# A vision tower on one core: the order of ScalarE's copies at the start of attention, and a filler product moved ahead of tile 1's scores

## The chip, the core and the metric

The kernel runs on one core of a Trainium2 chip. The metric is the device time of one execution in microseconds. TensorE is the matmul engine (PE in the profile, PEld its weight loads), VectorE is DVE, ScalarE is ACT, GpSimd is POOL, and SyncE (SP) issues most transfers. SPq and ACTq are the DMA instructions that SP and ACT issue.

## What is computed

32 images of 96 x 96 pixels are cut into 36 patches each, embedded to 256 numbers per patch, and two leading tokens are put ahead of them (38 tokens per image). One block follows: attention with 16 heads of 16 numbers, and a mixture of experts with a rotation and a gate. Cut to what matters here:

```python
x  = layernorm(h)
q  = layernorm(heads(x @ Wq.T), gq, bq)      # 16 heads of 16 numbers
k  = layernorm(heads(x @ Wk.T), gk, bk)
v  = heads(x @ Wv.T)
p  = softmax(where(causal, q @ k.T, -1e30))  # per image and head, 38 x 38
h  = h + heads_joined(p @ v) @ Wo.T + bo
...
h  = h + ffn(layernorm(h))                   # top 2 of 8 experts, matrix exponentials, gate
```

## The kernel before

The 32 images are worked on in NT = 11 tiles of three images, that is 114 tokens. Each engine has its own instruction stream, written out by hand; streams wait for one another with counting semaphores, and each stream keeps its order. Stages: embedding, the QKV products (`qkv_step`, once per tile), attention (`attn_step`, once per tile), top 2 and generators' powers, a loop over 25 slots of experts, and the rotation with the gate.

**The way of queries and keys.** After a tile's QKV product GpSimd scales its heads (`norm(t)`, L474). TensorE transposes them (`turn_qk(t)`, L1433). ScalarE copies the transposed heads out of PSUM into a staging tile with gain and bias, three activations (`keep_qk(t)`, L624 and L629; the trace calls this tile patch_sb, whose space it uses). It then waits for its own copies and issues the DMA that writes them to memory (L634, `qk_rows`). SP waits for that write and loads the tile back in another layout in six DMAs (`load_qk(t)`, L372 for queries, L373 for keys), and TensorE's `scores(t)` waits for all six. The staging tile has two slots, the loaded tile three. SP also loads the values of two tiles at a time in six DMAs (`load_v(t)`, L364). Its order is the load for tile 2, `load_v(2)`, then for t from 3 on `load_qk(t)`, and after each even t `load_v(t)`.

**A step of attention on TensorE**, `attn_step(t)`: `scores(t + 1)` (L1442 and L1445, two halves into two banks), `turn_probs(t)` (six transposes, L1458), from t = 2 on `output(t - 2)` (L1487), `values(t)` (L1471), `turn_att(t - 1)` (L1367) and `turn_qk(t + 5)`. There are two exceptions at the start. `turn_qk(4)` stands ahead of the steps, and `turn_qk(5)` stands in step 1 behind `scores(2)` and ahead of `turn_probs(1)`. `busy(1)`, in step 0 behind `scores(1)`, multiplies constants by constants (L1493, 512 columns) into bank 6; nothing reads the result.

**The same step on ScalarE**: `keep_pT(t)` copies the transposed probabilities out of PSUM (L645 and L647), `exp_half(t + 1)` twice (L639), `keep_attT(t - 1)` (L653), `keep_qk(t + 5)`. In step 0 it has `keep_qk(4)` and `keep_qk(5)`, one behind the other. `values(t)` waits for `keep_pT(t)`, and `turn_probs(t)` waits for both halves of `exp_half(t)`.

**VectorE** subtracts the maxima of the scores (`shift(t)`, L971 and L973, two halves). `scores(t + 1)` writes into the banks that `shift(t)` frees, `exp_half(t)` works on what `shift(t)` wrote.

**The end of the QKV stage.** ScalarE's `qkv_step(t)` copies the product and squares it (L604, L606). VectorE sums the squares (L913), after tile 10 sets the variances (L922), and ScalarE takes their root (`root(2)`, L618), loads the table for Exp (L678) and starts on `exp_half(0)`. The second half of `scores(0)` waits for the squares of tile 10, whose bank it needs.

Of the kernel before, what the change touches and what calls it, by code (L numbers as in the profile page):

```python
# [60 lines left out]
def vit_kernel(nc, patches, w_tok, w_qkv, w_o, w_pre, w1, w2, b2, gens, gens_t,  # L61
# [6 lines left out]
    with ctx:  # L68
# [181 lines left out]
        def col(c):  # L250
            return col_sb[:, c:c + 1]
# [33 lines left out]
        def attn_tiles(step):  # L285

            for t in range(NT):
                step(t, t % 2)

        def stage(t):  # L290
            return stage_sb[:, t % 2 * 2 * QKW:(t % 2 + 1) * 2 * QKW].rearrange("p (h c) -> p h c", h=2)
# [13 lines left out]
        def turn_bank(t):  # L305
            return bank[3 if t in (1, 3, 5) else 2]
# [4 lines left out]
        def ahead(t, n):  # L311
            return t + n < NT

        def behind(t, n):
            return t >= n
# [267 lines left out]
        def _(act):  # L583
# [16 lines left out]
            def qkv_step(t, s):  # L600
                if t == 6:
                    act.wait_ge(rstd1, 2)
                act.wait_ge(qk_made, t + 1)
                nc.scalar.activation(qk_sb[0:T, ds(t * 2 * D, 2 * D)], bank[4 + s][0:T, :], ACT.Copy, scale=r1_sb[0:T, ds(t, 1)])  # L604
                act.wait_ge(ss_set_cr, t + 1)
                nc.scalar.activation(sq_sb[0:T, s * 2 * D:(s + 1) * 2 * D], bank[4 + s][0:T, :], ACT.Square,  # L606
                                     scale=r1_sb[0:T, ds(t, 1)]).then_inc(qk_squared_cr, 1)
# [7 lines left out]
            def root(n):  # L615
                a, b = LOT[n] * 2 * NH, LOT[n + 1] * 2 * NH
                act.wait_ge(var_set, n + 1)
                nc.scalar.activation(newton_sb[0:T, a:b], ss_sb[0:T, a:b], ACT.Sqrt).then_inc(root_set, 1)  # L618

            def keep_qk(t):  # L620
                act.wait_ge(qk_turned, t + 1)
                if t >= 2:
                    act.wait_ge(d_stage[t % 2], 16 * (t // 2))
                nc.scalar.activation(stage(t)[:, :, 0:T], turn_bank(t)[:, 0:2 * T].rearrange("p (h m) -> p h m", h=2), ACT.Identity,  # L624
                                     scale=col(C_GQ), bias=col(C_BQ))
                src = turn_bank(t)[:, 2 * T:4 * T].rearrange("p (h i m) -> p h i m", h=2, i=IPT)
                dst = stage(t)[:, :, T:QKW].rearrange("p h (i a m) -> p h i a m", i=IPT, a=2)
                for a in range(2):
                    last = nc.scalar.activation(dst[:, :, :, a, :], src, ACT.Identity, scale=col(C_GK + a), bias=col(C_BK + a))  # L629
                last.then_inc(stage_set, 1)  # L630
                act.wait_ge(stage_set, t + 1)
                if t >= QRING:
                    act.wait_ge(d_qk[t % QRING], 96 * (t // QRING))
                act.dma_start(qk_dram[t % QRING].rearrange("(h p) c -> p h c", h=2), stage(t)).then_inc(d_stage[t % 2], 16)  # L634

            def exp_half(t, s, hf):
                act.wait_ge(shifted_cr, 2 * t + hf + 3)
                p = p_sb[0:T, s * CH + hf * CH // 2:s * CH + (hf + 1) * CH // 2]
                nc.scalar.activation(p, p, ACT.Exp).then_inc(probs_set, 1)  # L639

            def keep_pT(t):
                act.wait_ge(p_turned, 2 * t + 1)
                if behind(t, 1):
                    act.wait_ge(pv_made, t)
                nc.scalar.activation(pT_sb[0:T, 0:4 * T], bank[0][0:T, 0:4 * T], ACT.Copy).then_inc(pT_kept, 1)  # L645
                act.wait_ge(p_turned, 2 * t + 2)
                nc.scalar.activation(pT_sb[0:T, 4 * T:6 * T], bank[1][0:T, 0:2 * T], ACT.Copy).then_inc(pT_kept, 1)  # L647

            def keep_attT(t):
                act.wait_ge(att_turned, t + 1)  # L650
                if behind(t, 1):
                    act.wait_ge(wo_made, t)
                nc.scalar.activation(attT_sb[:, :], att_bank(t), ACT.Copy).then_inc(attT_kept, 1)  # L653

            def attn_step(t, s):
                keep_pT(t)
                if ahead(t, 1):
                    exp_half(t + 1, 1 - s, 0)
                    exp_half(t + 1, 1 - s, 1)
                if behind(t, 1) and ahead(t, 1):  # L660
                    keep_attT(t - 1)
                if t == 0:
                    keep_qk(4)
                if ahead(t, 5):
                    keep_qk(t + 5)

            for t in range(NT):
                if t in (6, 7):
                    keep_qk(t - 6)
                if t in (9, 10):  # L670
                    keep_qk(t - 7)
                qkv_step(t, t % 2)
                if t == 1:
                    root(0)
                if t == 4:
                    root(1)
            root(2)
            nc.scalar.activation(al_sb[:, 78:79], con_sb[:, K_ZERO:K_ZERO + 1], ACT.Exp)  # L678
            exp_half(0, 0, 0)
# [660 lines left out]
        def _(pe):  # L1340
# [84 lines left out]
            def turn_qk(t):  # L1425
                pe.wait_ge(qkn_set, t + 1)
                if t >= 6:
                    pe.wait_ge(stage_set, t)
                elif t >= 2:
                    pe.wait_ge(stage_set, t - 1)  # L1430
                for n in range(4):
                    at = t % 2 * 2 * D + n * 128
                    last = nc.tensor.transpose(turn_bank(t)[:, n * T:(n + 1) * T], qn_sb[0:T, at:at + 128], identT)  # L1433
                last.then_inc(qk_turned, 1)
# [3 lines left out]
            def scores(t, halves=(0, 1)):  # L1438
                pe.wait_ge(d_qk[t % QRING], 96 * (t // QRING + 1))
                for hf in halves:  # L1440
                    pe.wait_ge(shifted_cr, 2 * t + hf + 1)
                    nc.tensor.matmul(bank[5 - hf][0:T, 0:CH // 2], idb_sb[0:T, :], mask8, start=True, stop=False, skip_group_check=True)  # L1442
                    for n in range(4):
                        q0, k0 = (t % QRING * NH // 2 + 4 * hf + n) * T, t % QRING * CH + (4 * hf + n) * 2 * SEQ
                        last = nc.tensor.matmul(bank[5 - hf][0:T, n * 2 * SEQ:(n + 1) * 2 * SEQ], qd_sb[0:96, q0:q0 + T],  # L1445
                                                kc_sb[0:96, k0:k0 + 2 * SEQ], start=False, stop=True, skip_group_check=True)
                    last.then_inc(scored, 1)

            def turn_probs(t, s):
                pe.wait_ge(probs_set, 2 * t + 2)  # L1450
                if behind(t, 1):
                    pe.wait_ge(pT_kept, 2 * t)
                for n in range(6):
                    if n == 4 and behind(t, 2):
                        pe.wait_ge(attT_kept, t - 1)
                    w = (IPT if n < 5 else 1) * SEQ
                    p0 = s * CH + n * IPT * SEQ
                    last = nc.tensor.transpose(bank[n // 4][0:w, n % 4 * T:(n % 4 + 1) * T], p_sb[0:T, p0:p0 + w], identT)  # L1458
                    if n in (3, 5):
                        last.then_inc(p_turned, 1)  # L1460
# [15 lines left out]
            def turn_att(t, s):  # L1476
                pe.wait_ge(att_set, t + 1)
                if behind(t, 1):
                    pe.wait_ge(attT_kept, t)
                turn_two(att_bank(t), att_sb[0:T, s * D:(s + 1) * D]).then_inc(att_turned, 1)  # L1480
# [10 lines left out]
            def busy(n):  # L1491
                for k in range(n):
                    nc.tensor.matmul(bank[6][:, :], ident, con_sb[:, K_ID:K_ID + 512], start=True, stop=True)  # L1493

            def attn_step(t, s):
                if ahead(t, 1):
                    scores(t + 1)
                if t == 0:
                    busy(1)
                if t == 1:  # L1500
                    turn_qk(5)
                turn_probs(t, s)
                if behind(t, 2):
                    output(t - 2)
                values(t, s)
                if behind(t, 1) and ahead(t, 1):
                    turn_att(t - 1, 1 - s)
                if t > 0 and ahead(t, 5):
                    turn_qk(t + 5)
# [14 lines left out]
            pe.wait_ge(qk_squared_cr, NT + 2)  # L1524
            scores(0, (1,))
            pe.wait_ge(v_kept_cr, NT + 2)
            attn_tiles(attn_step)
            def turn_z(t, s):
                pe.wait_ge(zrow_set, t + 1)
# [320 lines left out]
```

## Time and profile before

| what | us |
|---|---|
| median of 3 runs | 317.14 (317.05 to 318.14) |
| the profiled execution, its own time | 316.48 |
| its span, from the first to the last instruction | 314.5 |
| TensorE busy | 296.2 (94% of the span) |
| VectorE, ScalarE, GpSimd busy | 179.3, 147.5, 144.7 |
| mean granted TensorE clock | 0.988 of full |

A busy share says how long an engine had an instruction at work, at whichever clock it was granted. Waits are read from the timeline: in brackets stands how long the engine was idle ahead of an instruction, and what ended that. Some 2.0 us of the execution's own time lie outside its span.

### The profile page before, as it was taken

The page shows a single profiled execution, that of the slowest core. Times are in us where ns is not written, and L with a number is a line of the kernel's source. Part 1 is how long each engine was busy: PE and PEld are TensorE (multiplying, and loading weights), DVE is VectorE, ACT ScalarE, POOL GpSimd, SP SyncE. Part 2 cuts the span into 40 slices and gives each one's busy share as a digit, 9 for nine tenths or more (in the row PEclk, how much of TensorE's full clock was granted, in tenths as well). Part 3 has the DMA queues.
Part 4 walks back from the last instruction along what each step waited for, and adds up shares of the span by engine and source line. Part 5 has one row for each costly group of instructions (what it writes and reads, how often), then busy time and mean ns, then how long its engine had stood idle before and what let it go on. Part 6 is the DMA issues. An engine that isn't in the chain of part 4 may idle for free.

```text
span 314.5 us, 5915 instructions
## 1 busy us (share of the span) xinstructions
PE 296.2 (94%) x1788; PEld 253.0 (80%) x1788; DVE 179.3 (57%) x509; ACT 147.5 (47%) x362; POOL 144.7 (46%) x161
## 2 busy tenths in 40 slices
PE   4999999988899999999998999999999999999894
PEld 4887655576799999777887889889998999989683
DVE  0148466786366779889795588676212232222476
ACT  0111356775445642754356844424343555553283
POOL 3002283707637467681013368677761555423261
PEclk9999999999789999999999999999999999999999
DMA  7573525587599676197315566455451466660753
GB/s 229 194 266 134 201 92 150 155 194 205 111 200 216 156 145 172 46 392 273 127 14 171 174 195 181 122 123 179 128 191 44 160 200 202 196 190 34 216 175 97
DMA packets 41091, 52.31 MB, mean 166 GB/s; under 512 B 20606, under 2 KB 33340, under 8 KB 40806
## 3 DMA queue, kind: packets, MB, share of 16 engines
q1 hardware_dynamic: 34518, 40.21, 44.5%
q0 software_dynamic: 2400, 6.56, 6.8%
q10 hardware_dynamic: 4144, 5.18, 4.8%
q8 instruction: 15, 0.25, 0.3%
q14 instruction: 14, 0.11, 0.1%
HBM read 40.86 MB, written 11.07 MB: 165 GB/s over the span
## 4 chain that ended last, share of the span: by engine, by line
PE 78%; DVE 9%; DMA 5%; ACT 3%; issue 2%; POOL 1%; DVEq 0%; ACTq 0%; SPq 0%
PE banks L1631 12%; PE banks L1640 12%; PE banks L1544 11%; PE banks L1343 8%; PE banks L1445 5%; PE banks L1471 5%; PE banks L1388 5%; PE banks L1487 3%; PE banks L1393 2%; DVE h_sb L1331 2%; PE banks L1537 2%; PE banks L1458 2%; PE banks L1618 2%; PE banks L1367 2%; DMA qn_sb<-z_rows,gidx_sb 1%
## 5 line engine op out<-in xcount | busy, mean ns | idle before, releaser
L1631 PE MATMUL banks<-qn_sb,w_sb 128*128 128x128 f32 x400 | 49.0, 276 | 0.4 <-issue 0.3
L1631 PEld LDWEIGHTS banks<-qn_sb,w_sb 128*128 128x128 f32 x400 | 46.7, 192 | 1.0 <-issue 1.0
L1640 PE MATMUL banks<-w_sb,sq_sb 128*128 x200 | 47.1, 379 | 0.0
L549 POOL DMA_INDIRECT y_rows<-pT_sb,sidx_sb x25 | 24.8, 992 | 42.6 <-DVE pT_sb L1264 42.0
L543 POOL DMA_INDIRECT qn_sb<-z_rows,gidx_sb x25 | 26.7, 1068 | 36.0 <-DVE gidx_sb L1166 20.6
L730 ACT ACTIVATE qn_sb<-banks,col_sb 128x128 f32<-128x128 f32 x50 | 20.1, 454 | 43.9 <-PE banks L1618 43.9
L1640 PEld LDWEIGHTS banks<-w_sb,sq_sb 128*128 128x128 f32 x200 | 36.7, 190 | 4.3
L1264 DVE TENSOR_TENSOR pT_sb<-banks,p_sb 128x256 f32<-128x256 f32 x25 | 10.6, 424 | 48.4 <-PE banks L1640 45.6
L741 ACT ACTIVATE sq_sb<-banks,col_sb 128x128 f32<-128x128 f32 x100 | 31.2, 364 | 13.5 <-PE banks L1631 13.5
L1343 PE MATMUL banks<-patch_sb,wtok_sb 128*128 128x252 f32 (+1 forms) x120 | 27.1, 391 | 4.1 <-DMA wtok_sb<-in_w_tok 4.1
L1343 PEld LDWEIGHTS banks<-patch_sb,wtok_sb 128*128 128x128 f32 x120 | 23.5, 214 | 6.6 <-DMA wtok_sb<-in_w_tok 4.1
L1471 PEld LDWEIGHTS banks<-vd_sb,pT_sb 114*114 114x114 f32 x132 | 17.8, 176 | 5.6 <-issue 4.8
L1471 PE MATMUL banks<-vd_sb,pT_sb 114*114 114x147 f32 x132 | 19.3, 287 | 2.6 <-ACT pT_sb L645 2.6
L1445 PE MATMUL banks<-kc_sb,qd_sb 96*114 96x76 f32 x176 | 21.7, 271 | 0.0
L1445 PEld LDWEIGHTS banks<-kc_sb,qd_sb 96*114 96x114 f32 x176 | 21.6, 192 | 0.1
L1388 PE MATMUL banks<-wqkv_sb,h_sb 128*114 128x512 f32 x44 | 20.7, 592 | 0.0
L485 POOL TENSOR_TENSOR vd_sb<-vrep_sb,con_sb 114x768 f32<-114x768 f32 x11 | 16.2, 1475 | 4.3 <-DMA vrep_sb<-v_rows 4.3
L496 POOL TENSOR_TENSOR att_sb<-p_sb 114x256 f32<-114x256 f32 x11 | 8.1, 738 | 21.8 <-DVE p_sb L995 21.8
L852 DVE TENSOR_TENSOR h_sb<-banks,col_sb 128x252 f32<-128x252 f32 (+1 forms) x10 | 3.5, 391 | 18.3 <-PE banks L1343 18.3
L598 ACT ACTIVATE h_sb<-banks 114x256 f32<-114x256 f32 x11 | 3.8, 382 | 21.1 <-PE banks L1376 21.1
L1393 PEld LDWEIGHTS banks<-wqkv_sb,h_sb 128*114 128x114 f32 x44 | 7.8, 178 | 6.4 <-issue 5.3
L474 POOL TENSOR_TENSOR qn_sb<-qk_sb,wtok_sb 114x512 f32<-114x512 f32 x11 | 11.5, 1056 | 3.0 <-DVE wtok_sb L935 2.3
(246 smaller groups left out, 593.6 us busy)
## 6 DMA issues: line engine op xcount, KB each, us to landing
w_sb<-in_w SPq DMA_DIRECT2D x25, 512.0 KB, 3.9
w_sb<-in_w SPq DMA_DIRECT2D x1, 4096.0 KB, 12.6
qk_rows<-patch_sb ACTq DMA_DIRECT2D x11, 342.0 KB, 4.9
vrep_sb<-v_rows SPq DMA_DIRECT2D x15, 216.0 KB
kc_sb<-qk_rows SPq DMA_DIRECT2D x33, 76.0 KB, 3.4
patch_sb<-in_patches SPq DMA_DIRECT2D x3, 756.0 KB, 4.7
qk_sb<-y_rows SPq DMA_DIRECT2D x10, 224.0 KB, 4.6
v_rows<-v_sb SPq DMA_DIRECT2D x11, 114.0 KB
```

The source lines that it names most:

```text
L485: pool.tensor_tensor(vd.rearrange("p h (i d) -> p h i d", d=HD), vrep_sb[0:T, r0:r0 + IPT * D].rearrange("p (i h d) -> p h i d", h=NH, d=H ...
L543: pool.indirect_dma_start(out=xs_sb[:, s * D:(s + 1) * D], out_offset=None, in_=z_dram, in_offset=bass.IndirectOffsetOnAxis(ap=gidx_sb[:, ...
L549: pool.indirect_dma_start(out=y_dram, out_offset=bass.IndirectOffsetOnAxis(ap=sidx_sb[:, j:j + 1], axis=0), in_=ys_sb[:, s * D:(s + 1) * D ...
L730: last = nc.scalar.activation(xsT_sb[:, (2 * s + c) * 128:(2 * s + c + 1) * 128], bank[1][:, c * 128:(c + 1) * 128], ACT.Identity, scale=c ...
L741: last = nc.scalar.activation(hidT_sb[:, s * HID + c * 128:s * HID + (c + 1) * 128], bank[2 + 2 * s + c // 2][:, (c % 2) * 128:(c % 2 + 1) ...
L1343: return nc.tensor.matmul(embed_out(g, c), wtok_sb[:, k * D + c * 128:k * D + (c + 1) * 128], patch_sb[:, at + k * w:at + (k + 1) * w], st ...
L1388: last = nc.tensor.matmul(bank[4 + s][0:T, :], hT(t, k), wqkv_sb[:, k * 3 * D:k * 3 * D + 2 * D], start=(k == 0), stop=(k == 1))
L1445: last = nc.tensor.matmul(bank[5 - hf][0:T, n * 2 * SEQ:(n + 1) * 2 * SEQ], qd_sb[0:96, q0:q0 + T], kc_sb[0:96, k0:k0 + 2 * SEQ], start=Fa ...
L1471: last = nc.tensor.matmul(bank[6 + n // 3][0:T, n % 3 * IPT * VW:(n % 3 * IPT + w) * VW], pT_sb[0:w * SEQ, n * T:(n + 1) * T], vd_sb[0:w * ...
L1544: last = nc.tensor.matmul(dst[:, m * D:(m + 1) * D], xT[:, k * D + m * 128:k * D + (m + 1) * 128], y[:, k * D:(k + 1) * D], start=(k == 0) ...
L1631: last = nc.tensor.matmul(bank[2 + 2 * s + c // 2][:, (c % 2) * 128:(c % 2 + 1) * 128], w1_sb[:, w0:w0 + 128], xsT_sb[:, (2 * s + k) * 128 ...
L1640: last = nc.tensor.matmul(bank[6 + s][:, 0:D], hidT_sb[:, s * HID + k * 128:s * HID + (k + 1) * 128], w2_sb[:, ds(e * 4 * D + k * D, D)], ...
```

## The change

ScalarE's stream changes in two places. `keep_qk(5)` goes from the end of step 0 to step 1, behind `keep_pT(1)`; `keep_qk(3)` goes from ahead of `qkv_step(10)` to behind it, ahead of `root(2)`. TensorE's `busy(1)` goes from behind `scores(1)` to ahead of it. No instruction is added or dropped, and the other engines' streams stay as they are.

```diff
@@ ScalarE @@
             def attn_step(t, s):
                 keep_pT(t)
+                if t == 1:
+                    keep_qk(5)
                 if ahead(t, 1):
                     exp_half(t + 1, 1 - s, 0)
                     exp_half(t + 1, 1 - s, 1)
...
                 if t == 0:
                     keep_qk(4)
-                if ahead(t, 5):
+                elif ahead(t, 5):
                     keep_qk(t + 5)
 
             for t in range(NT):
                 if t in (6, 7):
                     keep_qk(t - 6)
-                if t in (9, 10):
-                    keep_qk(t - 7)
+                if t == 9:
+                    keep_qk(2)
                 qkv_step(t, t % 2)
...
+            keep_qk(3)
             root(2)
@@ TensorE @@
             def attn_step(t, s):
                 if ahead(t, 1):
                     scores(t + 1)
-                if t == 0:
-                    busy(1)
                 if t == 1:
                     turn_qk(5)
                 turn_probs(t, s)
@@ TensorE, ahead of the steps @@
             scores(0, (1,))
             pe.wait_ge(v_kept_cr, NT + 2)
+            busy(1)
             attn_tiles(attn_step)
```

## Rows read from the trace of the kernel before

**Rows 1.** The page's first line.
```profile
span 314.5 us, 5915 instructions
```

**Rows 2.** TensorE from 67 to 97 us: start, length, engine, line, tiles, count, [idle before].
```profile
67.44 0.93 PE L1445 MATMUL banks<-kc_sb,qd_sb 96*114 96x76 f32 x8
69.29 0.31 PE L1442 MATMUL banks<-maskb_sb,idb_sb 114*114 114x304 bf16 x1 [0.92 <-DVE p_sb L973]
...
71.10 1.07 PE L1493 MATMUL banks<-con_sb 128*128 128x512 f32 x2
72.00 0.75 PE L1458 MATMUL banks<-con_sb,p_sb 114*114 114x114 f32 x6
73.29 1.81 PE L1471 MATMUL banks<-vd_sb,pT_sb 114*114 114x147 f32 x12 [0.54 <-ACT pT_sb L645]
...
77.26 0.75 PE L1458 MATMUL banks<-con_sb,p_sb 114*114 114x114 f32 x6
80.06 1.81 PE L1471 MATMUL banks<-vd_sb,pT_sb 114*114 114x147 f32 x12 [2.05 <-ACT pT_sb L645]
...
82.89 0.46 PE L1442 MATMUL banks<-maskb_sb,idb_sb 114*114 114x304 bf16 x1
...
91.32 0.29 PE L1442 MATMUL banks<-maskb_sb,idb_sb 114*114 114x304 bf16 x1
...
96.89 0.29 PE L1442 MATMUL banks<-maskb_sb,idb_sb 114*114 114x304 bf16 x1
```

**Rows 3.** Stretches: length; busy of PE, PEld, DVE, ACT, POOL; clock, DMA share, GB/s.
```profile
68.00:69.50 1.50, 0.58 (x6) 0.46 (x6) 1.43 (x4) 1.48 (x2) 0.00 (x0) 1.00 0.77 186
...
82.00:84.00 2.00, 2.00 (x12) 2.00 (x12) 1.42 (x5) 1.22 (x3) 0.43 (x1) 0.50 0.41 62
...
88.00:90.00 2.00, 2.00 (x12) 1.74 (x11) 0.76 (x2) 0.84 (x3) 0.00 (x0) 0.80 1.01 229
```

**Rows 4.** ScalarE and the DMAs that it issues, from 65 to 80 us.
```profile
65.23 0.37 ACTq L634 DMA_DIRECT2D qk_rows<-patch_sb  x1
65.65 0.69 ACT L604 ACTIVATE qk_sb<-banks,r_sb 114x512 f32<-114x512 f32 x1 [0.45 <-ACT patch_sb L629]
...
67.96 0.36 ACT L618 ACTIVATE w_sb<-ss_sb 114x192 f32<-114x192 f32 x1 [1.04 <-DVE ss_sb L922]
...
69.75 0.79 ACT L639 ACTIVATE p_sb<-p_sb 114x304 f32<-114x304 f32 x2
72.60 0.55 ACT L645 ACTIVATE pT_sb<-banks 114x456 f32<-114x456 f32 x1 [2.07 <-PE banks L1458]
...
75.41 0.37 ACTq L634 DMA_DIRECT2D qk_rows<-patch_sb  x1
77.47 0.54 ACT L624 ACTIVATE patch_sb<-banks,col_sb 128x228 f32<-128x228 f32 x1 [2.08 <-PE banks L1433]
...
78.90 0.37 ACTq L634 DMA_DIRECT2D qk_rows<-patch_sb  x1
79.37 0.55 ACT L645 ACTIVATE pT_sb<-banks 114x456 f32<-114x456 f32 x1 [0.50 <-ACT patch_sb L629]
```

**Rows 5.** VectorE's sum of tile 10's squares.
```profile
66.95 0.69 DVE L913 TENSOR_REDUCE ss_sb<-sq_sb 114x32 f32<-114x512 f32 x1 [0.48 <-ACT sq_sb L606]
```

**Rows 6.** SP's queue: first load of tile 3, first and last load of tile 5.
```profile
72.86 0.31 SPq L372 DMA_DIRECT2D qd_sb<-qk_rows  x1
...
86.77 0.31 SPq L372 DMA_DIRECT2D qd_sb<-qk_rows  x1
...
89.14 0.45 SPq L373 DMA_DIRECT2D kc_sb<-qk_rows  x1
```

**Rows 7.** Source L634 (the writes), 55 to 100 us: from issue to landing.
```profile
DMA to landing us min/median/max: 4.0/5.0/5.4
```

**Rows 8.** Source L373 (key loads): from 55 to 100 us, then that issued at 75.28.
```profile
DMA to landing us min/median/max: 2.2/3.4/5.0
...
DMA to landing us min/median/max: 4.9/4.9/4.9
```

## The prediction, written before the changed kernel was run

> **What bounds the kernel now.** I read the page first: TensorE is busy nearly throughout, so what counts is where it stands idle and where it runs at half clock. The chain of work that ended last names TensorE's lines for almost the whole stretch from the QKV stage to the end of the experts, so microseconds that TensorE loses in between reach the end. I then read the granted clock stretch by stretch, and it has one dip inside the work, in the first steps of attention. Last came each engine's timeline from 57 to 97 us, to see what TensorE waits for there.
>
> Three losses stand close together. (a) TensorE idles 0.92 us until VectorE has shifted the first half of tile 0's scores; only then may `scores(1)` overwrite the bank. The filler `busy(1)` runs 1.8 us later, from 71.10 to 72.00, and `turn_probs(0)` follows it without a gap [rows 2]. The probabilities had been ready at 69.75 + 0.79 = 70.54 [rows 4], so all of the filler's 0.90 us lies on the path. (b) `values(1)` starts at 80.06 after 2.05 us of idling [rows 2]. ScalarE's copy of tile 1's probabilities began only at 79.37, held by `keep_qk(5)` and its DMA issue from 77.47 to 79.27 [rows 4]. In step 0 the same wait is 0.54 us [rows 2]. (c) Close behind (b) the granted clock is 0.50, the 1.2 GHz level, from 82 us until within the stretch 88 to 90 [rows 3]. From `scores(3)` to `scores(4)` a step takes 91.32 - 82.89 = 8.43 us; the next takes 96.89 - 91.32 = 5.57 us [rows 2].
>
> **The filler.** `scores(0)` frees TensorE at about 67.44 + 0.77 = 68.2: such rows overlap the next one by 0.15 us. The filler's 0.90 us then lies in the idle stretch, 68.2 to 69.1, where `scores(1)` began at 69.29 [rows 2]. With the scores' start unchanged, `turn_probs(0)` follows them at 71.10 instead of 72.00: **0.90 us** gained, cover 1.1 us wide. Were that cover gone, the filler would cost its 0.90 us there instead.
>
> **`keep_qk(3)` behind `qkv_step(10)`.** ScalarE's copy of tile 10 waited 0.45 us behind it [rows 4]; VectorE's sum waited 0.48 us for the squares [rows 5]. So squares and sum come 0.45 us sooner. VectorE must then wait for TensorE's product of maxima, which limits the advance to about 0.34 us, and the first shift comes at about 68.95 for TensorE. `scores(1)` now starts when the filler ends, 69.1, a gain of 0.19 over 69.29. What the three copies and the issue cost moves to ScalarE. They take 79.27 - 77.47 = 1.8 us [rows 4]; begun at 66.35, they end at 68.2, so `root(2)` starts 0.26 us later than 67.96 and the table load and both Exps behind it slip by as much. The Exps end at 70.54 + 0.26 = 70.80, and with 0.1 us for the hand-over TensorE has them at 70.9. Its scores end at 69.1 + (71.10 - 69.29) = 70.9 as well. Thus `turn_probs(0)` starts at **70.92, 1.08 us sooner**. If ScalarE's slip were 0.5 us instead, the gain would be 0.85; if it were nothing, 1.1. The reciprocal of the roots on VectorE stands behind both shifts and does not wait for the root.
>
> The write of tile 3's heads is issued at 67.80 instead of 65.23 [rows 4]. A write takes 4.0 to 5.4 us to land [rows 7], so it lands between 71.8 and 73.2 us. SP's first load of tile 3 goes out at 72.86, behind other loads [rows 6]: its 2.6 us of slip shrink to 0 to 0.35 us.
>
> **`keep_pT(1)` ahead of `keep_qk(5)`.** In step 0 the copy begins 0.60 us after `turn_probs` (72.00 to 72.60), and `values` 0.69 us after the copy [rows 2, 4]. Step 1 will do the same: `values(1)` at 77.26 + 1.29 = 78.55 by the old clock of events instead of 80.06. That is **1.51 us**, and the wait shrinks from 2.05 to 0.54 us. Together with the first gain it starts at 80.06 - 2.59 = 77.47. On ScalarE `keep_qk(5)` stands now behind the copy, at about 77.5, which is where it was (77.47). Its DMA goes out at 78.95 (before 78.90 [rows 4]). Queued behind it are `exp_half(2)`, at 79.4 instead of 80.06, and TensorE's `turn_qk(6)`, which waits for `keep_qk(5)`'s copies (78.9) but comes only behind `values(1)` at 79.7. Both are covered by 0.8 us or more. What does not come sooner is the write of tile 5, while everything on TensorE does.
>
> **The clock.** The fall at 82.0 stands right behind the idle 2.05 us and `values(1)`. Idle stretches of 0.92 and 0.54 us in the same stage are followed by no fall; the clock is 1.00 from 68 to 69.5 us and on [rows 2, 3]. I take it that with 0.54 us idle the clock stays. It gives back 8.43 - 5.57 = 2.86 us from `scores(3)` on, and half of the 0.9 us between 82.0 and 82.89, 0.45 us: **3.31 us**. The bounds are 0 (it falls all the same) and 3.31. I take the upper one, since an idle stretch of 0.92 us is nearer to the coming case than one of 2.05.
>
> The Trainium skill speaks against this ("TensorE: Matmul & The Clock Gate", Part 4, PE-mode transpose): a transpose does not count as busy for the clock as a matmul does. By that rule the fall would stay here, and the sum would hold 0 instead of 3.31 us.
>
> **What is late next.** TensorE wants `scores(3)` at 82.89 - 2.59 - 0.45 = 79.85. The last key load of tile 3 was issued at 75.28 and took 4.9 us [rows 8], so it landed at 80.18, under the write of tile 4's heads (issued 75.41 [rows 4]). That write now starts 0.9 us sooner, the load up to 0.35 later. I take 80.15, between 79.5 and 80.8: **0.3 us** lost (0 to 0.95). `scores(4)` follows at 85.7. `scores(5)` wants to start at 85.7 + 5.57 = 91.3. Tile 5's loads follow on SP's queue those of tile 4, which wait for tile 4's write; that is 0.9 us sooner. So they run from 85.9 to 88.7, the last issued at 89.14 - 0.9 = 88.24 [rows 6]. Landing takes 2.2 to 5.0 us [rows 8]: 90.4 to 93.2. The nearest rows are those of a full queue; I take 3.9, so 92.1: **0.8 us** lost (0 to 1.9). From there on each write is issued with its step and the loads regain their lead. Everything after attention is released by work that moves with it, its large weight loads too; I count no gain or loss there.
>
> **The sum.** 1.08 + 1.51 + 3.31 - 0.3 - 0.8 = **4.8 us**. With the bounds of the terms it is 5.9 at best (no wait for loads), 0.85 + 1.51 + 3.31 - 0.95 - 1.9 = 2.8 at worst with the clock kept; two such waits full at once are unlikely, and I give this case 3.7 to 5.9. The profiled execution takes 316.48 us (span 314.5 [rows 1]), and 316.48 - 4.8 = 311.7. The median is 0.66 us above it, which gives 312.3. I say **312.0 us**, and 310.6 to 313.4 for this case alone.
>
> **Rivals.**
> - The clock falls all the same (chance 0.15). From the end of `scores(2)` to `scores(3)` TensorE has nothing but four groups of transposes and `values(1)`, and the change takes none of that away; only the wait among them shrinks. If it was this thin work and not the wait that lowered the clock, it falls again. Against it: `turn_probs(0)`, the wait of 0.54 us and `values(0)` are such a stretch too, if a shorter one, and no lower clock follows; nor does one follow 0.92 us of idling [rows 2, 3]. This is the case to which the Trainium skill's sentence on transposes ("TensorE: Matmul & The Clock Gate", Part 4) would lead. The slower TensorE then waits for no load, and 1.08 + 1.51 = 2.6 us remain: 313.9 to 314.6, say 314.3 us.
> - The loads become the bound (0.08). Both waits come out near their ends or a third follows, at `scores(6)`. For it: tile 5's write does not come sooner, and the DMA share is 1.01 from 88 to 90 us [rows 3]. Against it: the loads' usual 3.4 us [rows 8]. It saves 2 to 3.5 us: 313.8 us.
> - Slower or no gain (0.05). The write of tile 3's heads, started 2.6 us later among other transfers, lands so late that `scores(3)` starts no sooner than now, and the clock falls for the longer wait. Its place is that load; it decides from the point where the loads land 2.7 us later than 80.18, that is where the write lands at 75.6, taking 7.8 us. The longest seen is 5.4 [rows 7]. Each further microsecond is one lost: 317 to 319 us.
> - The change does not do what it says, since one of the two starts is bound elsewhere (0.02): 316 to 317 us.
>
> The main case has the remaining 0.70. A measurement of this kernel can tell about 0.5%, 1.6 us, from no change. The main case, the second rival and nearly all of the first end more than that below 317.14: faster 0.92, same 0.05, slower 0.03. The range is 310.2 to 315.0: it leaves out the slow cases and the tail of the main one.
>
> **What would show it.** In the changed kernel's trace: the filler (L1493) ahead of L1442 at 69.1 with no idling between; `turn_probs(0)` at 70.9; the wait ahead of `values(1)` 0.54 us, ended by L645; a clock of 1.00 from 75 to 95 us; `scores(3)` at 79.9 to 80.8 and, if it waited, a transfer as the releaser; a step of 5.57 us to `scores(4)`, and a wait up to 1.9 us at `scores(5)`. A clock of 0.50 anywhere between 76 and 92 us makes the prediction wrong by up to 3.3 us; so would a fall in a later stage that has none now.

## The result and the profile after

The changed kernel is faster, by less than half of what was forecast, and outside the range given. Its median is 315.72 us (20 executions, 312.0 to 320.84), that of the kernel before beside it 317.18 us. The ratio is 0.9937, with a 95% interval of 0.9914 to 0.9961, some 2.0 us. (The ratios here leave out executions far above the fastest ones; the table below counts them all.) The gain is small beside the spread of the executions: 6.0 us for the kernel before, 8.8 us for the changed one.

What spreads them is the clock. The granted clock was at its lower level for some microseconds in nearly every execution, not always at the same place. The mean granted clock comes with each execution, so the loss can be taken off: a stretch of length L at half clock lowers the mean by L/2 over the span, and costs L/2 where TensorE is the bound. (1 - mean clock) x span is therefore the time lost to the clock; what is left of the execution's time I call its time at full clock. Both, as means over executions with their standard errors:

| kernel | executions | median us | at full clock | lost to the clock |
|---|---|---|---|---|
| before (beside the experiments) | 75 | 317.58 | 312.29 ± 0.08 | 5.98 ± 0.29 |
| changed (20 and 12 of e8) | 32 | 315.99 | 312.43 ± 0.15 | 3.64 ± 0.30 |

At full clock the change is worth nothing (0.14 ± 0.17 us slower). All that it gives, some 2.3 us on the mean, is a clock that falls less. The profile shown with the prediction was one of the luckier executions of its kernel: it lost 314.5 x 0.012 = 3.8 us to the clock, where the mean is 6.0.

The profiled execution of the changed kernel took 318.67 us, with a span of 316.7 us and a mean clock of 0.984. That is 2.95 us above its median, so its waits are an example and not the mean; e8 below has a second profile of the same kernel. TensorE's rows from 66 to 97 us (L1445, L1448, L1461 and L1474 are L1442, L1445, L1458 and L1471 of before; the columns are those of [rows 2]):

```profile
66.96 0.29 PE L1445 MATMUL banks<-maskb_sb,idb_sb 114*114 114x304 bf16 x1
67.10 0.93 PE L1448 MATMUL banks<-kc_sb,qd_sb 96*114 96x76 f32 x8
67.86 1.07 PE L1496 MATMUL banks<-con_sb 128*128 128x512 f32 x2
68.77 0.29 PE L1445 MATMUL banks<-maskb_sb,idb_sb 114*114 114x304 bf16 x1
...
70.56 0.75 PE L1461 MATMUL banks<-con_sb,p_sb 114*114 114x114 f32 x6
71.85 1.81 PE L1474 MATMUL banks<-vd_sb,pT_sb 114*114 114x147 f32 x12 [0.54 <-ACT pT_sb L645]
...
75.83 0.75 PE L1461 MATMUL banks<-con_sb,p_sb 114*114 114x114 f32 x6
77.11 1.81 PE L1474 MATMUL banks<-vd_sb,pT_sb 114*114 114x147 f32 x12 [0.54 <-ACT pT_sb L645]
...
80.03 0.34 PE L1445 MATMUL banks<-maskb_sb,idb_sb 114*114 114x304 bf16 x1 [0.38 <-DMA kc_sb<-qk_rows]
...
86.38 0.34 PE L1445 MATMUL banks<-maskb_sb,idb_sb 114*114 114x304 bf16 x1 [0.57 <-DMA kc_sb<-qk_rows]
...
94.26 0.34 PE L1445 MATMUL banks<-maskb_sb,idb_sb 114*114 114x304 bf16 x1 [2.11 <-DMA kc_sb<-qk_rows]
```

Down to `values(1)` this is what was predicted. This execution is 0.35 us ahead at 67 us already. The filler lies at 67.86 and the scores follow it without idling; `turn_probs(0)` comes 3.60 us after the second half of `scores(0)`, against 72.00 - 67.31 = 4.69 before (67.31 is the start of the second half there, ahead of the first of [rows 2]):

```profile
67.31 0.29 PE L1442 MATMUL banks<-maskb_sb,idb_sb 114*114 114x304 bf16 x1
```

The wait ahead of `values(1)` is 0.54 us. Then TensorE waits for loads three times. The step from `scores(3)` to `scores(4)` takes 6.35 us and the next 7.88, where an unhindered one takes 5.57 [rows 2].

ScalarE in the same stretch, to be laid beside [rows 4]:

```profile
64.77 0.69 ACT L604 ACTIVATE qk_sb<-banks,r_sb 114x512 f32<-114x512 f32 x1 [1.25 <-PE banks L1391]
...
67.37 0.40 ACTq L634 DMA_DIRECT2D qk_rows<-patch_sb  x1
67.81 0.36 ACT L618 ACTIVATE w_sb<-ss_sb 114x192 f32<-114x192 f32 x1 [0.48 <-ACT patch_sb L629]
...
69.60 0.79 ACT L639 ACTIVATE p_sb<-p_sb 114x304 f32<-114x304 f32 x2
...
74.22 0.39 ACTq L634 DMA_DIRECT2D qk_rows<-patch_sb  x1
76.42 0.55 ACT L645 ACTIVATE pT_sb<-banks 114x456 f32<-114x456 f32 x1 [2.22 <-PE banks L1461]
...
78.54 0.37 ACTq L634 DMA_DIRECT2D qk_rows<-patch_sb  x1
```

The copy of tile 10 no longer waits for a `keep_qk`. The write of tile 3's heads is issued at 67.37, that of tile 4's 1.2 us sooner than before, and that of tile 5's at 78.54 against 78.90: with the 0.35 us of this execution taken off, not sooner at all, as the prediction said.

SP's queue after that, from `load_v(4)` over tile 5's loads to the first of tile 6 (start, length, queue, line):

```profile
83.42 2.02 SPq L364 DMA_DIRECT2D vrep_sb<-v_rows  x6
85.54 0.31 SPq L372 DMA_DIRECT2D qd_sb<-qk_rows  x1
85.89 0.46 SPq L373 DMA_DIRECT2D kc_sb<-qk_rows  x1
...
87.86 0.70 SPq L373 DMA_DIRECT2D kc_sb<-qk_rows  x1
88.66 0.93 SPq L372 DMA_DIRECT2D qd_sb<-qk_rows  x1
```

The three key loads among them, from issue to landing:

```profile
DMA to landing us min/median/max: 5.1/5.1/6.4
```

Tile 5's last load goes out at 87.86 us, within 0.4 us of the prediction, behind `load_v(4)`. It lands 6.4 us later, where the longest key load of the same stage before took 5.0 [rows 8]: 94.26, the very moment at which `scores(5)` starts. What runs beside it is different too. Since TensorE is earlier, ScalarE issues the write of tile 7's heads at 87.28 us, just ahead of that load; in the kernel before this write went out at 92.96, 3.8 us behind tile 5's last load (89.14 [rows 6]). ScalarE's two rows, after and before:

```profile
87.28 0.40 ACTq L634 DMA_DIRECT2D qk_rows<-patch_sb  x1
...
92.96 0.37 ACTq L634 DMA_DIRECT2D qk_rows<-patch_sb  x1
```

The stretches of TensorE's clock (columns as in [rows 3]):

```profile
80.00:94.00 14.00, 11.55 (x92) 10.38 (x92) 8.88 (x24) 7.81 (x20) 8.65 (x10) 1.00 0.92 184
94.00:96.00 2.00, 1.74 (x13) 1.74 (x13) 0.30 (x1) 0.00 (x0) 2.00 (x3) 0.75 0.87 220
96.00:101.00 5.00, 5.00 (x22) 4.52 (x22) 2.35 (x6) 1.49 (x4) 1.09 (x1) 0.50 0.87 201
101.00:103.00 2.00, 2.00 (x14) 1.78 (x13) 0.40 (x4) 0.00 (x0) 0.00 (x0) 0.79 0.18 30
103.00:160.00 57.00, 55.45 (x370) 48.34 (x369) 47.37 (x182) 28.98 (x66) 27.07 (x26) 1.00 0.55 178
160.00:163.20 3.20, 3.20 (x25) 2.71 (x24) 3.13 (x18) 2.17 (x3) 0.00 (x0) 1.00 0.00 0
163.20:166.60 3.40, 3.40 (x10) 2.73 (x9) 3.01 (x16) 0.06 (x1) 1.82 (x2) 0.51 0.37 89
```

The fall at 82 us is gone. In its place the clock falls right behind the wait for tile 5, from 95 until within the stretch 101 to 103, and once more at 163.2, behind 22 small bf16 products of the generators' stage.

### The profile page after: what moved, and what is told of

It reads as the page before. It is cut to its first block, busy times and chain, and to the rows that moved or that the text cites. A ratio compares the mean times of both kernels' runs of the same rounds, so it can differ in the third digit from the quotient of the medians.

```text
span 316.7 us, 5915 instructions
## 1 busy us (share of the span) xinstructions
PE 298.1 (94%) x1788; PEld 253.5 (80%) x1788; DVE 179.8 (57%) x509; ACT 147.4 (47%) x362; POOL 144.8 (46%) x161
## 4 chain that ended last, share of the span: by engine, by line
PE 70%; DVE 13%; DMA 8%; SPq 3%; issue 2%; ACT 2%; POOL 1%; DVEq 1%; ACTq 0%
PE banks L1633 11%; PE banks L1642 10%; PE banks L1546 10%; PE banks L1346 8%; PE banks L1391 6%; PE banks L1448 3%; PE banks L1474 3%; PE banks L1396 3%; PE banks L1490 3%; DVE h_sb L1334 2%; PE banks L1539 2%; DMA kc_sb<-qk_rows 2%; DVE qk_sb L1216 2%; DMA qk_rows<-patch_sb 2%; DMA qn_sb<-z_rows,gidx_sb 2%
## 5 line engine op out<-in xcount | busy, mean ns | idle before, releaser
L1474 PEld LDWEIGHTS banks<-vd_sb,pT_sb 114*114 114x114 f32 x132 | 18.8, 185 | 4.2 <-issue 3.3
L1474 PE MATMUL banks<-vd_sb,pT_sb 114*114 114x147 f32 x132 | 20.3, 296 | 1.1 <-ACT pT_sb L645 1.1
L1448 PE MATMUL banks<-kc_sb,qd_sb 96*114 96x76 f32 x176 | 21.2, 266 | 0.0
L1448 PEld LDWEIGHTS banks<-kc_sb,qd_sb 96*114 96x114 f32 x176 | 20.9, 187 | 0.1
L645 ACT ACTIVATE pT_sb<-banks 114x456 f32<-114x456 f32 x11 | 6.1, 550 | 17.3 <-PE banks L1461 17.3
L974 DVE TENSOR_REDUCE mx_sb<-banks 114x8 f32<-114x304 f32 x22 | 10.2, 464 | 5.2 <-PE banks L1448 4.9
```

The source lines that it names most:

```text
L1474: last = nc.tensor.matmul(bank[6 + n // 3][0:T, n % 3 * IPT * VW:(n % 3 * IPT + w) * VW], pT_sb[0:w * SEQ, n * T:(n + 1) * T], vd_sb[0:w * ...
```

## The experiments

Each was executed beside the kernel before. All numbers are taken as above.

| kernel | executions | median us | at full clock | lost to the clock | ratio to before, 95% |
|---|---|---|---|---|---|
| e1 changed, tile 5's loads first | 12 | 314.55 | 312.17 ± 0.23 | 2.09 ± 0.50 | 0.9904, 0.9861 to 0.9946 |
| e2 changed, wait at `scores(5)` filled | 12 | 316.10 | 314.42 ± 0.21 | 2.08 ± 0.42 | 0.9953, 0.9918 to 0.9989 |
| e3 before, wait at `values(1)` filled | 12 | 314.00 | 312.51 ± 0.16 | 2.44 ± 0.51 | 0.9946, 0.9900 to 0.9992 |
| e4 before, copies moved alone | 12 | 318.25 | 313.44 ± 0.28 | 4.30 ± 0.51 | 0.9970, 0.9922 to 1.0018 |
| e5 e1, and `keep_qk(4)` early | 6 | 315.27 | 311.97 ± 0.27 | 2.73 ± 0.91 | 0.9897, 0.9829 to 0.9966 |
| e6 before, `keep_qk(3)` moved alone | 12 | 317.19 | 312.25 ± 0.19 | 4.89 ± 0.27 | 1.0009, 0.9975 to 1.0043 |
| e7 before, filler moved alone | 12 | 315.92 | 311.98 ± 0.41 | 4.03 ± 0.55 | 0.9974, 0.9936 to 1.0013 |
| e8 changed again | 12 | 316.72 | 312.50 ± 0.21 | 3.94 ± 0.42 | 0.9955, 0.9910 to 1.0000 |
| e9 e5, small products parted | 6 | 314.34 | 312.83 ± 0.42 | 2.00 ± 1.06 | 0.9876, 0.9834 to 0.9918 |
| e10 before, tile 5's loads first | 6 | 318.43 | 312.45 ± 0.40 | 5.54 ± 0.68 | 1.0011, 0.9972 to 1.0049 |
| e11 e5 again | 6 | 311.79 | 311.17 ± 0.26 | 1.94 ± 0.98 | 0.9801, 0.9764 to 0.9839 |

**Tile 5's loads ahead of `load_v(4)`** (e1 on the changed kernel, e10 on the kernel before):

```diff
             for t in range(3, NT):
-                load_qk(t)
+                if t != 5:
+                    load_qk(t)
+                if t == 4:
+                    load_qk(5)
                 if t % 2 == 0:
                     load_v(t)
```

> The changed kernel with SP's six loads of tile 5 ahead of load_v(4) instead of behind it. Theory: in the changed kernel TensorE waits 2.1 us or more at scores(5) because tile 5's rows go out only at 85.5 to 87.9 us, behind load_v(4), and take up to 6.4 us under other transfers; the idling then lowers the clock at 95 us, which costs 3.4 us. If so, the loads now go out 2.1 us sooner, the wait at scores(5) is under 0.7 us, no clock of 0.50 lies between 90 and 102 us, and the time is 2 to 5 us below the changed kernel's: 311 to 313.5 us. Rival (the transfers are too many in this stretch whatever their order): the wait stays above 1.5 us or moves to values(4), which needs load_v(4), and the time is that of the changed kernel, 315 to 316 us.

> The kernel before with SP's loads of tile 5 ahead of load_v(4), and nothing else. Theory: there TensorE comes late enough that no load is waited for, so the order is worth nothing by itself: time at full clock 312.1 to 312.5 us, about 6 us lost to a lower clock, ratio 1.00 within the error. Rival (the order helps in itself, the changed parts do not matter): time at full clock under 311.8 us or a loss to the clock under 4 us.

In e1's profile TensorE's waits from 77 to 94 us are these three, and none is at `scores(5)`:

```profile
77.32 1.81 PE L1477 MATMUL banks<-vd_sb,pT_sb 114*114 114x147 f32 x12 [0.54 <-ACT pT_sb L648]
...
80.77 0.34 PE L1448 MATMUL banks<-maskb_sb,idb_sb 114*114 114x304 bf16 x1 [0.90 <-DMA kc_sb<-qk_rows]
...
87.30 0.34 PE L1448 MATMUL banks<-maskb_sb,idb_sb 114*114 114x304 bf16 x1 [0.76 <-DMA kc_sb<-qk_rows]
```

The clock, from the same profile's stretches:

```profile
80.00:94.00 14.00, 12.47 (x103) 11.52 (x104) 9.10 (x24) 7.62 (x20) 6.38 (x7) 1.00 0.86 195
94.00:104.00 10.00, 10.00 (x83) 9.25 (x82) 7.28 (x20) 5.42 (x15) 8.18 (x8) 1.00 0.87 191
```

The profile shows what the theory said. With the wait at `scores(5)` gone, the loss to the clock falls from 3.64 to 2.09 us (1.55 ± 0.58), and the mean time of all executions from 316.07 to 314.26 us (± 0.65 on the difference). The median, 314.55, is 1 us above the expected range, since 2.09 us are still lost to the clock. At full clock the order gives only 0.26 ± 0.27 us. So the wait of 2.1 us is not what the mean execution loses at `scores(5)`, or part of it moves on, as to the 0.90 and 0.76 us above. In the kernel before the same order is worth nothing (e10), as TensorE comes late enough there.

**The waits filled with products of constants.** e2 puts three of them into the scores' bank ahead of the wait for tile 5's loads, e3 puts two into the wait of the kernel before ahead of `values(1)`:

```diff
e2, changed kernel:
             def scores(t, halves=(0, 1)):
+                if t == 5:
+                    pe.wait_ge(shifted_cr, 2 * t + 1)
+                    for k in range(3):
+                        nc.tensor.matmul(bank[5][:, :], ident, con_sb[:, K_ID:K_ID + 512], start=True, stop=True, skip_group_check=True)
                 pe.wait_ge(d_qk[t % QRING], 96 * (t // QRING + 1))
e3, kernel before:
                 if behind(t, 1):
                     pe.wait_ge(sel_set, t)
+                if t == 1:
+                    busy(2)
                 for n in range(6):
```

> The kernel before, with two more products of constants in TensorE's wait of 2.05 us ahead of values(1). Nothing else moves. Theory of the prediction (the wait lowers the clock at 82 us, which costs 3.3 us): the clock stays at 1.00 there, and the time falls by 2.5 to 3.5 us, to 313.7 to 314.7 us, less what tile 5's loads take back. Rival (transposes and values(1) are too thin whatever stands in the wait): the clock falls at 82 us as before, and the time stays at 317 us.

> The changed kernel with three products of constants (512 columns each, 0.86 us each at full clock) written to the scores' own bank while TensorE waits for tile 5's rows. The start of scores(5) should move by at most 0.6 us. Theory (idling lowers the clock): the wait of some 2.5 us is filled, the clock stays at 1.00 between 90 and 102 us, and the step from scores(5) to scores(6) takes 5.6 us instead of 8.9; time 312 to 313.5 us. Rival (the clock falls for something else, such as the share of transposes): it falls at the same place and the time stays at 315 to 316 us.

e3's profile shows the fillers (L1495), then 0.23 us of waiting and `values(1)`:

```profile
78.68 1.89 PE L1495 MATMUL banks<-con_sb 128*128 128x512 f32 x4
80.81 1.84 PE L1473 MATMUL banks<-vd_sb,pT_sb 114*114 114x147 f32 x12 [0.23 <-ACT pT_sb L645]
```

Its clock from there on, where [rows 3] had 0.50:

```profile
78.00:82.00 4.00, 3.77 (x22) 2.46 (x21) 1.30 (x3) 2.89 (x7) 3.54 (x4) 1.00 0.41 112
82.00:90.00 8.00, 8.00 (x70) 7.41 (x68) 5.74 (x17) 4.63 (x12) 3.99 (x5) 1.00 0.92 177
```

The schedule of e3 is worth the same as before: 312.51 at full clock against 312.29. The loss to the clock drops from 5.98 to 2.44 us. Transposes and `values(1)` stand there as before, so the rival that they lower the clock whatever stands in the wait falls. Two products of constants gave as much as the whole change: the mean of all executions falls from 318.27 to 314.94 ± 0.60 us, that of the changed kernel is 316.07 ± 0.37, and the ratios above overlap. The profiled execution of e3 still lost 5.4 us at other places: the clock fell at 70.5 us behind the 0.92 us ahead of `scores(1)`, at 159.5 us, and at 299.4 us behind 1.72 us of waiting for GpSimd. The first of these:

```profile
70.00:74.00 4.00, 3.73 (x17) 2.14 (x15) 2.52 (x5) 0.72 (x3) 2.67 (x5) 0.59 0.82 226
```

e2 missed its mark. In its profile the long wait, 2.20 us, stands one step sooner, at `scores(4)`:

```profile
87.61 0.50 PE L1449 MATMUL banks<-maskb_sb,idb_sb 114*114 114x304 bf16 x1 [2.20 <-DMA kc_sb<-qk_rows]
```

The clock fell near its end, at 87.2 us. The fillers at 96.3 us met no wait, and the kernel is 2 us longer at full clock (314.42). The mean loss to the clock is 1.6 us below that of the changed kernel, which would fit the theory, but the one profile does not show the filled wait. For its question e2 is inconclusive. It shows that the late loads can be those of another tile, as up to there its streams are those of the changed kernel.

**One part at a time.** e4, e6 and e7 put one of the three parts of the diff above on the kernel before; e8 is the changed kernel once more.

> The kernel before with one part of the change alone: ScalarE copies tile 1's probabilities ahead of keep_qk(5). Theory: values(1) starts 1.5 us sooner (78.5 instead of 80.06), its wait is 0.54 us, the clock does not fall at 82 us, and TensorE then waits at scores(5) for tile 5's rows, as in the changed kernel but 1.1 us less, since TensorE comes 1.1 us later: some 1 to 1.6 us. Time 313 to 316 us, by whether the clock falls behind that wait. Rival (this part gives only its 1.5 us): 315.6 us with the clock falling at 82 us.

> The kernel before with keep_qk(3) behind qkv_step(10), nothing else. Theory: scores(1) starts 0.34 us sooner, at 68.95 instead of 69.29 by the clock of the profile before, turn_probs(0) 0.3 us sooner, and values(1) keeps its wait of 2.05 us; tile 3's rows still land before scores(3). Time at full clock 312.0 us against 312.3; the clock falls as often as in the kernel before. Rival (the later write of tile 3 is what makes the loads late): a wait for a load of over 0.5 us at scores(3), (4) or (5), and a time at full clock above 312.6 us.

> The kernel before with the filler product ahead of scores(1) instead of behind it, nothing else. Theory: it lies in the wait ahead of scores(1), turn_probs(0) starts 0.90 us sooner, values(1) still waits 2.05 us for ScalarE. Time at full clock 311.4 to 312.0 us, less than 0.9 us below that of the kernel before, as the loads give some of it back; the clock falls as often as before. Rival (the loads bound the stretch from scores(3) to scores(5) in the kernel before already): time at full clock 312.3 us, nothing gained.

> The changed kernel once more, beside the others on one chip, as their measure. Theory: the wait at scores(5) comes from tile 5's loads under other transfers, so it is there again in some size (1 to 3 us over scores(4) and scores(5) together), while the place where the clock falls changes with it from one execution to the next. Time at full clock 312.2 to 312.6 us, 3.5 us lost to a lower clock on the mean, median 315 to 316 us. Rival (the first profile was an exception): both waits under 0.8 us and a median of 312 us.

e7 does on TensorE what was said. From `scores(0)`'s second half to `turn_probs(0)` it takes 3.80 us instead of 4.69, and `values(1)` keeps its 2.05 us:

```profile
66.50 0.29 PE L1442 MATMUL banks<-maskb_sb,idb_sb 114*114 114x304 bf16 x1
...
70.30 0.75 PE L1458 MATMUL banks<-con_sb,p_sb 114*114 114x114 f32 x6
```

Its time at full clock, 311.98 ± 0.41, is in the expected range, but cannot be told from that of before; nor can e6's 312.25 ± 0.19. e7 lost 4.03 us to the clock and not as much as before. In e6 the wait ahead of `scores(1)` is 0.66 us instead of 0.92, and no load is waited for, so the later write of tile 3 harms nothing by itself. In both profiles the wait ahead of `values(1)` is followed by a low clock of 10.2 us, from 79.3 and 79.9 us on. The profiled execution with which the prediction was made had 6.8 us. The clock of e7:

```profile
78.00:80.00 2.00, 1.63 (x10) 1.54 (x10) 0.00 (x0) 1.17 (x4) 1.08 (x1) 0.83 0.64 206
80.00:89.00 9.00, 9.00 (x42) 8.24 (x41) 3.90 (x11) 3.25 (x8) 3.90 (x4) 0.50 0.66 160
89.00:91.00 2.00, 2.00 (x15) 1.78 (x14) 0.68 (x4) 0.00 (x0) 0.00 (x0) 0.86 1.16 158
```

e4 came out slower than expected, 318.25 us. Its wait at `values(1)` is the 0.54 us that was expected, and the clock does not fall there. But its profile has 2.33 us at `scores(4)`, with a fall behind it at 90.5 us:

```profile
89.77 0.34 PE L1444 MATMUL banks<-maskb_sb,idb_sb 114*114 114x304 bf16 x1 [2.33 <-DMA kc_sb<-qk_rows]
```

Its time at full clock is 1.1 us above that of before. Why this part alone comes out worse at full clock than with the other two is open. e8 repeats the first result. Its wait for a load is 1.48 us at `scores(4)`, with a fall at 88.5 us behind it and another at 160 us:

```profile
87.17 0.34 PE L1445 MATMUL banks<-maskb_sb,idb_sb 114*114 114x304 bf16 x1 [1.48 <-DMA kc_sb<-qk_rows]
```

Tile 5's last key load is late here as well: it took 6.9 us, issued at 87.29 beside tile 7's write at 87.20. With TensorE at half clock by then, `scores(5)` did not wait for it.

**Tile 4's rows earlier** (e5 and, again, e11; both with the order of e1):

```diff
                 keep_pT(t)
-                if t == 1:
-                    keep_qk(5)
+                if t < 2:
+                    keep_qk(t + 4)
                 if ahead(t, 1):
                     exp_half(t + 1, 1 - s, 0)
...
-                if t == 0:
-                    keep_qk(4)
-                elif ahead(t, 5):
+                if t > 0 and ahead(t, 5):
                     keep_qk(t + 5)
```

> The changed kernel with tile 5's loads ahead of load_v(4), as in the first experiment, and keep_qk(4) on ScalarE ahead of exp_half(1) instead of behind it, so that the write of tile 4's heads starts 0.9 us sooner. Theory: the waits for loads at scores(3), scores(4) and scores(5), 0.38 + 0.57 + 2.3 us in the changed kernel, are what ate its gain; here scores(4) waits under 0.3 us and scores(5) not at all. The time at full clock comes to 311 to 311.8 us (312.2 with the loads' order alone), and the time lost to a lower clock stays under 2.5 us on the mean: median 312.5 to 314.5 us. Rival (transfers are limited as a whole in this stretch): scores(3) or a later step waits longer for it, and the time at full clock stays at 312.2 us.

> The kernel of the fifth experiment again, which had only 6 executions, beside the one with the parted small products. Theory: time at full clock 311.7 to 312.2 us, 2.1 to 2.7 us lost to a lower clock, median 314 to 315 us; no wait above 1.1 us for a load at scores(3), (4) or (5). Rival: as the changed kernel, 315.7 to 316.7 us.

This version beats both kernels. Over both runs (12 executions) the time at full clock is 311.57 ± 0.22 us, 0.86 ± 0.27 below the changed kernel's, and 2.33 us are lost to the clock; the mean is 313.90 us, 2.2 ± 0.9 below. The two runs differ from each other: e5's median, 315.27, is above its expected range, e11's, 311.79, below. The ratios 0.9897 and 0.9801 differ because e11 had four of six executions with next to no fall, and e5 two. In e5's profile `scores(4)` waited 1.03 us, where under 0.3 was expected, and the clock was low for 3.4 us from 87.8 us on:

```profile
86.50 0.34 PE L1446 MATMUL banks<-maskb_sb,idb_sb 114*114 114x304 bf16 x1 [1.03 <-DMA kc_sb<-qk_rows]
```

The profile of e11, with no fall at all, spans 309.6 us. A load is waited for once, 0.46 us at `scores(4)`, and `values(4)` now waits for the values that `load_v(4)` brings later:

```profile
85.80 0.34 PE L1446 MATMUL banks<-maskb_sb,idb_sb 114*114 114x304 bf16 x1 [0.46 <-DMA kc_sb<-qk_rows]
...
95.73 1.84 PE L1475 MATMUL banks<-vd_sb,pT_sb 114*114 114x147 f32 x12 [0.91 <-POOL vd_sb L488]
```

So part of the rival was right too: the transfers are many, and the wait moved in part.

**The small products parted** (e9, on e5's kernel): `invert` takes its bounds as arguments.

```diff
+                if k == 6:
+                    invert(NT, 2 * NT)
...
-                if k == 5:
-                    invert()
+                if k == 4:
+                    invert(0, NT)
```

> The kernel of the fifth experiment (tile 5's loads first, keep_qk(4) early) with the 22 small bf16 products of `invert` (75 columns each, 2.95 us in one piece) in two halves: eleven behind product 4 of the generators' powers, eleven behind product 5. In four profiles so far the clock fell for 3.41 us at 159 to 164 us, right behind or in these small products, with TensorE not idle. Theory: thin work lowers the clock as idling does; parted by 1.7 us of full products it no longer does. No clock of 0.50 between 154 and 168 us; the time lost to a lower clock is 1 to 2 us on the mean against 2.1 to 2.7, at 0 to 0.5 us more at full clock for waits on VectorE: median 312.5 to 314.5 us. Rival: the falls there have nothing to do with the small products, and the loss stays at 2.1 us or more.

Its median, 314.34, is within the expected range. Its profile has no fall, and TensorE waits 0.57 us for VectorE ahead of the first half. Six executions lose 2.00 us on the mean, one of them 7.0 us. That cannot be told from e5 and e11: inconclusive. What lowers the clock at 160 us stays open.

## Why the prediction was wrong

- *What bounds the kernel, and the three losses*: right. e3 and e7 showed two of them one at a time.
- *The filler, 0.90 us*: right (e7: 0.89). *With `keep_qk(3)`, 1.08 us*: right, 1.09 us in the profile after.
- *`keep_pT(1)` ahead of `keep_qk(5)`, 1.51 us*: right. The wait is 0.54 us in every profile of a kernel that has it.
- *The clock, 3.31 us*: the mechanism was right, and a wait of 0.54 us no longer lowers the clock at that place. That the 0.92 us ahead of `scores(1)` brings no fall held for the one execution looked at; in the profiles of e3, e4 and e10, which keep that wait, the clock is at its lower level for 3.4 us from 70 to 71 us on, and it is not in any of the profiles of kernels that have the filler there (changed, e1, e2, e5, e7, e8, e9, e11). By these profiles the filler's move has a gain that the sum did not have. The size was taken from one execution: the wait lowers it for 6.8 to 10.2 us, and e3 gives back 3.5 us on the mean. The sentence of the Trainium skill on transposes ("TensorE: Matmul & The Clock Gate", Part 4, PE-mode transpose), weighed in the prediction, would have kept the fall. The changed kernel's trace does not agree: the same transposes stand around a wait of 0.54 us, and the granted clock stays at 1.00.
- *What is late next, 0.3 and 0.8 us*: **this step failed.** Against 5.57 us a step, the two steps from `scores(3)` lost 0.78 and 2.31 us, besides 0.38 us ahead of them: 3.5 us instead of 1.1. The chain was named rightly (tile 5's write not sooner, its loads behind `load_v(4)`) and the issue times were within 0.4 us. Mis-sized was the landing: I carried over 3.9 us with 5.0 as the bound, from a trace in which TensorE ran at half clock meanwhile. Tile 5's last key load took 6.4 us here, 6.9 in e8 and 7.4 in e2, each issued within 0.6 us of the write of tile 7's heads; in the trace before it took 5.0, with that write 3.8 us behind it. That this write slows the load is what these traces suggest; no run here moves it alone, and the DMA share from 85 to 94 us is nearly the same, 1.02 against 1.01 before. Put at nothing was the wait at `scores(4)`, to which the prediction gave no term: it is 0.57, 1.48, 2.20 and 2.33 us in the profiles of the changed kernel, e8, e2 and e4. At full clock the forecast had 1.08 + 1.51 - 0.3 - 0.8 = 1.5 us of gain and got none: 312.43 against 312.29 us. The order of the loads and the earlier rows (e5, e11) brought 0.86 us of it back.
- *The second step that failed* hangs on the first: the clock's term was kept apart from the loads' term. A fall followed the wait of 2.1 us for a load as one had followed the wait of 2.05 us for ScalarE, and e8's wait of 1.48 us too. The prediction had the rival of the loads and the rival of the clock, but no case in which the first brings on the second. Both profiles of the changed kernel show that case. Both also have a fall of 3.4 us at 160 to 164 us, a stage for which the prediction counted no gain or loss; it costs 1.7 us, and stands some 60 us behind these loads. On the mean the clock gave 2.3 us instead of 3.31.
- The forecast of 312.0 us is what the executions with hardly a fall take (312.0, 312.4 and 312.76, 3 of 20). The middle of the executions is 3.7 us above it. That those few come so near is in part luck: the forecast counted on 1.5 us of schedule that they do not have.

## What to carry to other kernels

Where the clock falls behind an idle stretch, price the idling at its length and the fall together, and carry both to the next wait that appears: a microsecond won ahead of a late load is not only given back, it can bring the fall with it, as in the profiles here. Take the landing times of loads from a stretch with the traffic that will be there, not from one in which the consumer was slow. Where executions spread, split each one's time by its mean granted clock; the two parts showed here what the medians alone did not.

## What the runs showed of the hardware

Two products without a use, put into a wait that stayed as long, cut the time lost to the clock by 3.5 us on the mean (e3). The place of a fall differs between executions of one kernel. The lower level was granted for 3.4 to 10.2 us at a time in these profiles. It came behind waits of 0.9 to 2.3 us, though not behind each of them (0.92 us in the trace before, 0.90 in e1 and 1.44 in e9 brought none), in no profile right behind the 0.54 us ahead of `values(1)`, and also behind the small bf16 products at 160 us, where TensorE was never idle. Key loads of 76 KB took between 2.2 us (before) and 7.4 us (e2) to land in this one stage.
